# A vision tower on one core: position 0 computed once, and token rows regrouped through memory

## What was changed

A tile holds 126 rows of the 36 patch positions of all images, one after the other, behind one row for position 0; 2304 rows make 18 tiles of 126 and one of 36, so there are 19 tiles in steps of 4, 4, 4, 4 and 3. Two tiles hold 7 images. Position 0 is computed in row 0, and its part in the taps of positions 1 and 2 (`kz`) is computed once and added. The rows go through a buffer in memory (`token_rows`): a store of a pair of tiles, then loads of v and of the gates in the order of the Toeplitz product, into `V3` and `G3` (111 = 3 x 37 partitions). In the last step the chunks with v are projected first. v of two images is transposed at once. Core of the diff:

```diff
-POS = 40
-TILE_IMAGES = 3
-ROWS = TILE_IMAGES * POS
-TILES = -(-IMAGES // TILE_IMAGES)
+HALF_ROWS = 126
+ROWS = HALF_ROWS + 1
+PAIR_IMAGES = 2 * HALF_ROWS // PATCHES
+TILES = -(-IMAGES * PATCHES // HALF_ROWS)
...
+        tokens = nc.dram_tensor("token_rows", [IMAGES * PATCHES + 1, ROW], F32, kind="Internal").ap()
...
-        BLOCKS_AT = {(1, 1): [0], (2, 0): [1], (2, 1): [2], (3, 0): [3], (3, 1): [4], (4, 0): [5]}
+        BLOCKS_AT = {(1, 1): [0], (2, 0): [1], (2, 1): [2], (3, 0): [3, 4], (3, 1): [5, 6], (4, 0): [7, 8]}
...
+        def order(g, k):
+            return (k + 3) % len(ZCH) if g == LAST else k
...
-        def move(queue, p, parts, signal):
...
+        def to_memory(queue, t, n, rows, first, last, signal):
+            dst = bass.AP(tokens.tensor, t * HALF_ROWS * ROW + first, [[ROW, rows], [HALF_ROWS * ROW, n], [1, last - first]])
+            queue.dma_start(dst, staged(t)[1:1 + rows, 0:n, first:last]).then_inc(signal, 16)
+
+        def v_back(queue, image, n, signal):
+            for g in range(GROUPS):
+                src = bass.AP(tokens.tensor, image * PATCHES * ROW + g * DG, [[ROW, PATCHES], [PATCHES * ROW, n], [1, DG]])
+                queue.dma_start(V3[g * SEQ + 1:(g + 1) * SEQ, image:image + n], src).then_inc(signal, 16)
...
+        def position_zero(queue, v_signal, g_signal):
+            queue.wait_ge(toep_made, 2 * GROUPS)
...
+            for p in range(POOL_PAIR):
+                write_rows(sp, p)
+                if p:
+                    read_rows(sp, p - 1, moved_v, moved_g)
+            read_rows(sp, POOL_PAIR - 1, moved_v, moved_g)
+            position_zero(sp, moved_v, moved_g)
+            sp.wait_ge(vtok_ready, TILES)
+            to_memory(sp, DVE_SCALES, 2, HALF_ROWS, 0, D, written_v)
+            to_memory(sp, TILES - 1, 1, TAIL_ROWS, 0, D, written_v)
+            sp.wait_ge(written_v, 16 * 2)
+            v_back(sp, image, IMAGES - image, tail_v)
...
+            act.wait_ge(gate_last, TILES - DVE_SCALES)
+            to_memory(act, DVE_SCALES, 2, HALF_ROWS, D, ROW, written_g)
+            to_memory(act, TILES - 1, 1, TAIL_ROWS, D, ROW, written_g)
+            act.wait_ge(written_g, 16 * 2)
+            gates_back(act, image, IMAGES - image, tail_g)
...
             def first_taps(g, c):
...
+                if g == 0:
+                    tt(kz[0:m, ch, :], convw_sb[0:m, ch, 4:6], z_bank(n)[0:m, 0:1].broadcast_to([m, 2]),
+                       ALU.mult).then_inc(kz_ready, 1)
...
+                tt(dst[:, :, 0:2], dst[:, :, 0:2], kz[0:m, ch, :].unsqueeze(1).broadcast_to([m, imgs, 2]), ALU.add)
...
+            dve.wait_ge(moved_g, 16 * GROUPS * (POOL_PAIR + 1))
+            dve.wait_ge(pool_g, 16 * GROUPS)
+            dve.wait_ge(tail_g, 16 * GROUPS)
...
-            warm_up(WARM_MOVE[0])
...
-            pe.wait_ge(moved_act, 16 * sum(ACT_PARTS.values()))
+            warm_up(WARM_MOVE)
+            pe.wait_ge(moved_v, 16 * GROUPS * (POOL_PAIR + 1))
+            pe.wait_ge(pool_v, 16 * GROUPS)
+            pe.wait_ge(tail_v, 16 * GROUPS)
...
-                for j in range(TILE_IMAGES):
-                    ins = nc.tensor.transpose(bank[t % 2][0:64, j * ROWS:(j + 1) * ROWS],
-                                              X3[:, TILE_IMAGES * t + j, ORDERS, :], ident_sb[0:ROWS, 0:ROWS])
+                for j, image in enumerate(TURNS[k]):
+                    ins = nc.tensor.transpose(bank[k % 2][0:128, j * GSEQ:(j + 1) * GSEQ],
+                                              V3[:, image:image + 2, :].rearrange("p b d -> p (b d)"),
+                                              ident_sb[0:GSEQ, 0:GSEQ])
```

More of the change, by code:

```diff
@@ L52, with run_words @@
 STEPS = [list(range(t, min(t + BATCH, TILES))) for t in range(0, TILES, BATCH)]
-SPARE_STEPS = [3, 5]
-PITCH = 2 * POS
-STRIP = (DG - 1) * PITCH + POS
+WIDE = 1 + BATCH * HALF_ROWS
+SPARE_STEPS = [3]
+GSEQ = GROUPS * SEQ
+PITCH = 2 * SEQ
+def run_words(channels):
+    return (channels - 1) * PITCH + SEQ
 BLK = 8
@@ L93, in build @@
         rstd = sb("rstd", [ROWS, TILES])
-        uTA = sb("uTA", [128, 2, BATCH * ROWS])
-        uTB = sb("uTB", [128, 2, BATCH * ROWS])
-        zc = sb("zc", [128, 2, len(ZCH), BATCH * ROWS])
+        uTA = sb("uTA", [128, 2, WIDE])
+        uTB = sb("uTB", [128, 2, WIDE])
+        zc = sb("zc", [128, 2, len(ZCH), WIDE])
         nmax = sb("nmax", [ROWS, TILES, ORDERS])
@@ L100, in build @@
         rsum = sb("rsum", [ROWS, TILES, ORDERS])
[L101 to L107, removed]
+        ROW = (ORDERS + 1) * D
+        stage = sb("stage", [ROWS, BATCH, ROW])
+        posb_sb = stage[:, 0:2].rearrange("p t d -> p (t d)")[:, 0:4 * D].rearrange("p (s a d) -> p s a d", s=2, a=2)
@@ L108, in build @@
+        V3 = sb("V3", [GSEQ, IMAGES, DG])
+        G3 = sb("G3", [GSEQ, IMAGES, ORDERS, DG])
+        filt_sb = sb("filt_sb", [128, 2, ORDERS, PITCH])
         fpar_sb = sb("fpar_sb", [128, 2, 4])
[L109 to L112, removed]
+        lags_sb = sb("lags_sb", [128, SEQ + GROUPS])
+        env = sb("env", [128, 2, SEQ])
+        fabs = sb("fabs", [128, 2, ORDERS, SEQ])
@@ L113, in build @@
+        rnorm = sb("rnorm", [128, ORDERS, SEQ])
         ones_sb = sb("ones_sb", [128, 128])
[L114 to L122, removed]
+        scratch = nc.dram_tensor("filter_rows", [ORDERS, D, PITCH], F32, kind="Internal").ap()
@@ new lines, in build @@
+        tokens = nc.dram_tensor("token_rows", [IMAGES * PATCHES + 1, ROW], F32, kind="Internal").ap()
+        toep_sb = [sb(f"toep{i}_sb", [128, DG * GSEQ]) for i in range(ORDERS)]
+        toep = [m[0:GSEQ, :].rearrange("p (a b) -> p a b", b=GSEQ) for m in toep_sb]
+        HALF_DG = DG // 2
+        late_image = IMAGES - -(-run_words(HALF_DG) // (ORDERS * DG))
+        strip1_sb = sb("strip1_sb", [GSEQ, run_words(HALF_DG)])
+        STRIPS = [(0, 0, DG, toep_sb[1][0:GSEQ, 0:run_words(DG)]),
+                  (1, HALF_DG, HALF_DG, G3[:, late_image:].rearrange("p b a d -> p (b a d)")[:, 0:run_words(HALF_DG)]),
+                  (1, 0, HALF_DG, strip1_sb[:, :])]
@@ L141, in build @@
         zflat = zc[:, 0].rearrange("p a b -> p (a b)")
[L142 to L147, removed]
+        ytmp = [zflat[0:GSEQ, k * 512:(k + 1) * 512].rearrange("p (b d) -> p b d", d=BLK) for k in range(2)]
+        spare = xflat[0:ROWS, 0:BATCH * ROW].rearrange("p (t d) -> p t d", t=BATCH)
+        zlast = zc[:, 1].rearrange("p a b -> p (a b)")
+        vTA = [zlast[:, k * WIDE:(k + 1) * WIDE] for k in range(2)]
+        vTB = [zlast[:, (2 + k) * WIDE:(3 + k) * WIDE] for k in range(2)]
         n2TA, n2TB = uTA, uTB
-        tflat = toep0_sb[0:ROWS, :]
+        tflat = toep_sb[0][0:ROWS, :]
         used = [0]
@@ L200, in build @@
         vtok_ready = sem("vtok_ready")
-        moved = [sem(f"moved{k}") for k in range(4)]
-        moved_pool = [sem(f"moved_pool{k}") for k in range(4)]
-        moved_act = sem("moved_act")
+        written = [sem(f"written{p}") for p in range(TILES // 2 - 1)]
+        written_v = sem("written_v")
+        written_g = sem("written_g")
+        moved_v, moved_g = sem("moved_v"), sem("moved_g")
+        pool_v, pool_g = sem("pool_v"), sem("pool_g")
+        tail_v, tail_g = sem("tail_v"), sem("tail_g")
+        kz_ready = sem("kz_ready")
         env_exp = sem("env_exp")
@@ L208, in build @@
         toep_made = sem("toep_made")
-        toep_in = [sem(f"toep_in{i}") for i in range(ORDERS)]
+        toep_in = [sem(f"toep_in{i}") for i in range(len(STRIPS))]
         y_ready = sem("y_ready")
@@ L248, in pairs_of, with columns @@
             return list(range(STEPS[g][0] // 2, STEPS[g][-1] // 2 + 1))
+        def order(g, k):
+            return (k + 3) % len(ZCH) if g == LAST else k
+        def columns(g):
+            n = min(BATCH * HALF_ROWS, IMAGES * PATCHES - g * BATCH * HALF_ROWS)
+            return slice(0 if g == 0 else 1, 1 + n), n // PATCHES
         def turned_in(g, c):
@@ L261, in logits_behind, with gates @@
             return [t // BATCH - 2] if t >= 2 * BATCH and t % BATCH == 1 else []
-        PAIRS = [[ts[k], ts[k + 1]] for ts in STEPS for k in range(0, len(ts), 2)]
+        PAIRS = [ts[k:k + 2] for ts in STEPS for k in range(0, len(ts), 2)]
+        V_FIRST = STEPS[-1][:2], STEPS[-1][2:]
+        TURNS = [list(range(s + a, min(s + b, IMAGES), 2))
+                 for s in range(0, IMAGES, 2 * PAIR_IMAGES) for a, b in ((0, 8), (8, 14)) if s + a < IMAGES]
         def staged(t):
             return (spare if t // BATCH in SPARE_STEPS else stage)[:, t % BATCH:]
+        def gates(t):
+            return staged(t)[:, 0, D:].rearrange("p (g a d) -> p g a d", g=GROUPS, a=ORDERS)
         def slot_free(queue, t):
@@ L277, in slot_free, with strips @@
                 p = (t - BATCH * (2 if step > SPARE_STEPS[0] else 1)) // 2
[L278 to L283, removed]
+                queue.wait_ge(written[p], 16 * (2 if p == 0 else 1))
+        def strips(queue, n):
+            i, first, channels, dst = STRIPS[n]
```

(167 more changed lines are left out.)

142 lines of the change are left out of this document (74 added, 68 removed).

## The program it belongs to

```
h = concat([cls, patches @ proj_w.T + proj_b], axis=1) + pos_embedding      # (64, 37, 192)
u = layernorm(h)
z = causal_conv3(u @ W_lin.T + b_lin) + conv_b                                # 576 channels, along the 37 positions
x0, x1, v = z[:192], z[192:384], z[384:] + u
for i in range(2):                       # h_i: windowed, normalised filter of 37 lags a channel
    v = v + softmax(x_i, channels) * (causal_conv(h_i, v) + v * Bmat_i)
h = h + v + v @ W_out.T + b_out
n = layernorm(h); logits = n @ weights_in.T                                    # 21 nodes
h = h + (gelu of the logits on a path of 11 nodes through a binary tree) @ weights_out
```

## Where the time went without the edit

| | us |
|---|---|
| time, median of 2 runs | 235.41 (235.16 to 235.67) |
| profiled execution | 236.27 |
| its span | 233.7 |
| TensorE busy in the span | 210.9 (90%) |
| VectorE busy | 154.6 (66%) |
| ScalarE busy | 90.6 (39%) |
| GpSimd busy | 72.7 (31%) |
| packets of the transfers | 14602, 23.40 MB |

### Profiler output for the unedited kernel

How to read it: one execution, slowest core, us unless ns; L and a number is a source line. 1 busy time by engine, 2 the same in 40 slices (tenths; PEclk the granted TensorE clock), 3 DMA queues, 4 the chain that set the end, 5 groups by cost and what they waited for, 6 DMA issues and landing times.

```text
span 233.7 us, 3556 instructions
## 1 busy us (share of the span) xinstructions
PE 210.9 (90%) x1182; PEld 163.6 (70%) x1182; DVE 154.6 (66%) x426; ACT 90.6 (39%) x252; POOL 72.7 (31%) x105
## 2 busy tenths in 40 slices
PE   6999799999999999986967999999979999989474
PEld 3899578677587667433544459999958999877363
DVE  4358276665778767768697506777748877895933
ACT  2000313246595568495544100000046668624410
POOL 8220200202684565686764500000002222210900
PEclk9999999999999999999995699999999999999959
DMA  6999566555345232023233420000000000000515
GB/s 203 359 406 408 152 139 209 136 184 136 81 140 162 63 95 74 27 84 96 72 97 107 135 78 0 0 3 0 4 0 0 0 3 0 0 3 1 151 40 158
DMA packets 14602, 23.40 MB, mean 100 GB/s; under 512 B 3076, under 2 KB 10654, under 8 KB 14344
## 3 DMA queue, kind: packets, MB, share of 16 engines
q1 hardware_dynamic: 11196, 17.64, 24.3%
q10 hardware_dynamic: 1692, 3.32, 4.4%
q0 software_dynamic: 1696, 2.22, 3.3%
HBM read 14.93 MB, written 2.15 MB: 73 GB/s over the span
## 4 chain that ended last, share of the span: by engine, by line
PE 75%; DVE 10%; ACT 7%; issue 3%; DMA 3%; SPq 1%; DVEq 0%; ACTq 0%
PE bank L819 17%; PE bank L850 14%; PE bank L927 14%; PE bank L803 4%; PE bank L950 4%; DVE toep_sb L576 3%; PE bank L951 3%; PE bank L864 3%; PE bank L942 3%; DMA xbuf<-in_xT 3%; PE bank L831 2%; PE bank L987 2%; PE bank L962 2%; PE bank L961 2%; PE bank L834 2%
## 5 line engine op out<-in xcount | busy, mean ns | idle before, releaser
L611 DVE SCALAR_TENSOR_TENSOR zc<-bank,convw_sb,zc 128x432 f32<-128x432 f32 (+3 forms) x30 | 18.8, 628 | 27.4 <-ACT zc L471 27.4
L535 ACT COPY xbuf<-bank 64x120 f32<-64x120 f32 x66 | 16.6, 252 | 47.3 <-PE bank L942 46.1
L407 POOL TENSOR_SCALAR vareps<-mv 120x4 f32<-120x4 f32 (+1 forms) x12 | 2.9, 242 | 98.5 <-DVE mv L592 98.5
L927 PEld LDWEIGHTS bank<-X,toep_sb 120*120 120x120 f32 x256 | 31.2, 184 | 1.5 <-DMA X<-xbuf 0.9
L927 PE MATMUL bank<-X,toep_sb 120*120 120x128 f32 (+1 forms) x256 | 32.0, 289 | 0.1
L471 ACT ACTIVATE zc<-bank,convw_sb 128x444 f32<-128x444 f32 (+3 forms) x30 | 20.8, 700 | 28.9 <-PE bank L850 28.6
L850 PE MATMUL bank<-uTA,wlinA_sb 128*128 128x444 f32 (+3 forms) x60 | 27.3, 536 | 0.7 <-ACT uTB L454 0.7
L426 POOL TENSOR_SCALAR stage<-stage,rsum 120x192 f32<-120x192 f32 x24 | 18.1, 762 | 28.7 <-DVE rsum L628 28.7
L819 PE MATMUL bank<-wproj_sb,xbuf 128*120 128x192 f32 x144 | 26.5, 336 | 0.5 <-DMA wproj_sb<-in_wproj 0.4
L819 PEld LDWEIGHTS bank<-wproj_sb,xbuf 128*120 128x120 f32 x144 | 23.8, 186 | 3.3 <-issue 1.9
L850 PE MATMUL bank<-uTB,wlinB_sb 128*128 128x444 f32 (+3 forms) x60 | 25.8, 511 | 0.0
(11 more groups left out here) (88 smaller groups left out, 362.5 us busy)
## 6 DMA issues: line engine op xcount, KB each, us to landing
toep_sb<-in_xT SPq DMA_DIRECT2D x10, 360.0 KB, 9.2
xbuf<-in_xT ACTq DMA_DIRECT2D x8, 360.0 KB, 5.5
X<-stage SPq DMA_DIRECT2D x45, 60.0 KB
toep_sb<-filter_rows SPq DMA_DIRECT2D x3, 793.8 KB
X<-filter_rows SPq DMA_DIRECT2D x3, 793.8 KB
out_rows<-h SPq DMA_DIRECT2D x11, 180.0 KB, 2.1
xbuf<-in_xT SPq DMA_DIRECT2D x4, 360.0 KB, 6.4
X<-stage POOLq DMA_DIRECT2D x24, 60.0 KB, 2.4
```

The source lines that it names most:

```text
L535: nc.scalar.copy(dst.rearrange("p (j l) -> p j l", j=TILE_IMAGES), src[:, g]).then_inc(vT_copied, 1)
L611: nc.vector.scalar_tensor_tensor(dst[:, :, 1:SEQ], src[:, :, 0:SEQ - 1], convw_sb[0:m, c, 1:2], dst[:, :, 1:SEQ], ALU.mult, ALU.add).then_ ...
L927: ins = mm(y_block(n)[:, :, j:j + wide], toep[i][:, d, :], X3[:, 0:IMAGES, ORDERS, d:d + wide], start=True, stop=True)
```

## A guess before measuring

It took TensorE, then a ScalarE and VectorE chain, then the products and a by-tile output stage as bounds, not transfer volume; -7, -4, -0.5, -6 and -0.5 summed to -18, giving 217.5 us, 209 to 229.

## Measured

Slower: a run takes 80.1% more time than it did.

The changed kernel takes 424.38 us (median of 11 runs, 423.54 to 427.78) against 236.15 us (10 runs) for the kernel before, measured beside it: a ratio of 1.801, with a 95% interval of 1.795 to 1.808.

A forecast was written before the change was run, and what follows sets the result against it.

The forecast's parts named there:

- in none is the transfer volume the limit: Whole kernel: three stages set the time, and transfer volume limits none of them; no size given.
- strongest way to a slower kernel: Row loads before the products: some 20 us late, TensorE's clock down at the start, 238 us; any slower outcome 0.08.
- both of its signs: At the start of the products: loads of the moved rows come late by some 20 us, and TensorE's clock is down.
- The front: Steps before the products: one of some 15 us goes, fuller last step +3, wider taps and added additions +5; -7 us.
- The move of the rows: Between last softmax scale and first product: v written while gates are made, so about 4 of 6.04 us go.
- The products: Toeplitz stage: the same 256 matmuls with 111 rows for 120, -0.5 us.
- the bad case: Start of the products: late row loads and TensorE's clock down, giving 238 us; any slower outcome had chance 0.08.
- The output stage: After the products: three tiles less and half the transposes of v, ScalarE copies about as many pieces; -6 us.
- The end: Close of the kernel: fewer rows in the second half of the tree, less one more store; -0.5 us.

## Looking back

### Why the prediction was wrong

It forecast 217.5 us, within 209 to 229; the kernel takes 424.4 against 236.2 before. The main cause of the slowdown: the new row counts, 37 partitions for the filter strips and 127 for the output stores and the position embedding, put each of these transfers on one of the 16 DMA engines, at 25 to 28 GB/s and a DMA share of 0.06 to 0.08, with one packet under way at a time for 94% of the time or more. Cutting nothing but these transfers, into 32 + 5 and 112 + 15 partitions, brought the changed kernel from 424.4 to 234.9 us. Cutting the strips alone gave 311.5, the stores alone 367.5. Cutting the stores of the kernel before from 120 into 113 + 7 took it from 236.0 to 299.4.

The step that failed is that the forecast put the change in these transfers at nothing. It opened with "in none is the transfer volume the limit" and costed the tiles' new shape only by matmuls, taps, copies and the move of the rows; the strips, the position embedding and the output were taken over from the kernel before as if 40 to 37 and 120 to 127 changed nothing. Volume was indeed not the limit (26.70 MB against 23.40); how many engines carry a transfer was, and the sum had no term for it. Behind a 37-partition strip of 695 KB (37 rows of 4699 words) SyncE was held for 27.2 us, which is 25.6 GB/s; the ten 127-partition stores of the output held it for 64.9.

The forecast's strongest way to a slower kernel was that the loads of the moved rows, in pieces of 256 and 512 bytes and behind position 0 in their queue, come late by some 20 us, and that the products start at a lower clock. That names the wrong transfers: 112.9 us of the loss lay in the loads of the filter and 56.9 in the stores of the output, and the row moves only stood behind the former. With those transfers cut, both of its signs do appear, at a few us.

In the profile of the kernel with those transfers cut, the other terms can be judged against the kernel before, from 233.7 to 234.0 us of span (one profile of each):

- The front, said to give 7 us, gave 3.5: the last softmax scale ends at 128.28 (127.68 + 0.60) instead of 131.80. One step less was right; but a step of four tiles takes 21.0 us (43.21 to 64.23) where it took 19.7, and the first product begins at 10.13 where it began at 8.85.
- The move of the rows, said to give 4 us of the 6.0 between the last scale and the first product, cost 2.0 more: 8.05 us (128.28 to 136.33). That v would be under way while the gates are made is where it failed. The last v is ready at 120.5, but its store is issued at 125.42, behind the loads and the six transfers of position 0 in SyncE's order. The pair of tiles before it is stored by GpSimd with its gates, at 124.03; that store takes 5.1 us and the last load of v behind it 5.4 to land. Both queues have issued their last load of v by 131.6, so both would probably have to be mended; this is read from the trace and wasn't tried.
- The products, said to give 0.5 us, cost 2.4 (34.46 for 32.02). TensorE's granted clock was 0.50 (1.2 GHz) in the stretch from 135 to 140 us that holds their first 3.7 us, where the kernel before had 1.00, after TensorE had stood still from 130 to 135 us. The warm-up no longer fills the wait: the changed kernel runs 8 warm-up matmuls, done at 129.80, where the kernel before ran 16 that lasted to the first product. The forecast had the lower clock only in the bad case. At the full clock, from 145 to 160 us, 122 products are made where the kernel before made 124, so 111 rows for 120 gave nothing.
- The output stage gave 3.5 us instead of 6: from the end of the products to the end of the last addition 57.7 us instead of 61.2. TensorE, busy 12.00 of 12 us from 178 to 190 us before, is busy 9.76 now; 1.5 of the 2.2 us that it stands still there it waits for ScalarE's copies of the transposed v, of which the stage has 54 instead of 66.
- The end, said to give 0.5 (with the tree's fewer rows, which are counted in the output stage here), cost 2.9: from the last addition to the end 5.5 us instead of 2.6. The additional store of position 0 is issued last, at 230.24, and takes 3.4 us to land, where the stores of the tiles take 1.5 to 1.9. Each of those is cut in two in this run, so part of the 2.9 may belong to the cut.

In sum -3.5 + 2.0 + 2.4 - 3.5 + 2.9 = +0.3 us of span, where -18 was forecast; the medians differ by -1.2.

### What to carry to other kernels

When a tile's row count changes, go through every transfer that has this count as its outer size, also those the change doesn't mean to touch, and ask how many of the 16 engines it can be divided over: 37, 113 and 127 left one, 40 had ten and 32 had sixteen rows under way at once. Here 25 to 28 GB/s, a DMA share of 0.06 and long issue times on one queue were the sign of it, and cutting the transfer into a part whose count divides by 16 (32, 112) and a small rest mended it without another change. A transfer taken off the critical path by its data is still on it by its place in an in-order queue: look at what is issued ahead of it.

### What the runs showed that was not expected

Issuing is not free of the transfer: SyncE took three strips at once and was then held 13.7 to 27.2 us at each further one, so that transfers for other purposes waited behind a single busy engine. And the loss is at the engine, not per packet or per call: with the strips cut into twice as many loads, of the same rows, the loads were issued in 6.43 us instead of 122.
